# Eight transfers for the maxima's rows, base sums ahead of scatters, and early loads for routing

## What was changed

Each item's rows of the maxima go out in eight transfers of sixteen source partitions and two destination partitions, in place of sixteen with eight and one. The buffers for the inverse sums of the first four chunks and for the attention output of chunk 0 are allocated outside both phases. During the last attention item SyncE stores the inverse sums of the first 28 items, loads the first four chunks' inverses and chunk 0's attention output. Routing then loads only the rest. GpSimd issues `base(c)` ahead of `scatter(c - 2)`, where it came behind `scatter(c - 2)` before (the order was base(c), scatter(c - 1), base(c + 1)).

```diff
     LEAD = 6 * SM_KT
-    MROW_IN = 16 * MROWS * 2 * (P // 32)
+    MROW_IN = 16 * MROWS * (P // 32)
     NIDS = ids_d.shape[0] // P
-    WO, GW, GBI, G2, B2, XN, XB = kept
+    WO, GW, GBI, G2, B2, XN, XB, INVA, OT0 = kept
     NCH, TG, C = len(XN), BANK // P, XN[0].shape[2]
...
                     for a in range(MROWS):
-                        for h in range(2):
-                            row = h * HALF + STACK + a
-                            rows = QS[slot][row:row + 1, :, :].bitcast(F32).rearrange(
-                                "o p (t g i) -> o (p t) g i", g=P // 32, i=32)
-                            j = (a * 2 + h) * PAIRS * QT
-                            for g in range(P // 32):
-                                sp.dma_start(rows[:, :, g, :], MT[s % 2][g * 32 + j:g * 32 + j + PAIRS * QT, :]
-                                             ).then_inc(mrow_in[slot], 16)
+                        rows = QS[slot][STACK + a:STACK + a + HALF + 1:HALF, :, :].bitcast(F32).rearrange(
+                            "h p (t g i) -> h (p t) g i", g=P // 32, i=32)
+                        j = a * 2 * PAIRS * QT
+                        for g in range(P // 32):
+                            sp.dma_start(rows[:, :, g, :], MT[s % 2][g * 32 + j:g * 32 + j + 2 * PAIRS * QT, :]
+                                         ).then_inc(mrow_in[slot], 16)
 
...
                                      ).then_inc(sums_in, 16)
+                    if left == 0:
+                        sp.wait_ge(inverted, 1)
+                        sp.dma_start(rs_d[0:SUMS_KEPT * GH, :], SS[:, :]).then_inc(inv_out, 16)
+                        sp.wait_ge(inv_out, 16)
+                        for g in range(HEADS // GH):
+                            first = g * QC
+                            sp.dma_start(INVA[g * GH:(g + 1) * GH, :, :],
+                                         rs_d[first * GH:(first + QC) * GH, :].rearrange("(c h) q -> h c q", h=GH)
+                                         ).then_inc(inv_out, 16)
+                            raw = oraw_d[first].rearrange("(h r) q -> h r q", r=P // GH)
+                            half = slice((g % 2) * GC, (g % 2 + 1) * GC)
+                            sp.dma_start(OT0[half, g // 2, :], raw[:, 0:HD, :]).then_inc(inv_out, 16)
                     sp.wait_ge(o_sb, i * RING + (s + 3))
...
                 bodies(sp, body)
-                sp.wait_ge(inverted, 1)
-                sp.dma_start(rs_d[0:SUMS_KEPT * GH, :], SS[:, :]).then_inc(inv_out, 16)
-                sp.wait_ge(inv_out, 16)
+                sp.wait_ge(inv_out, 16 + 32 * (HEADS // GH))
                 sp.wait_ge(ids_out, 16)
...
         SS = m.sb("ss", [LATE * GH, BANK])
-        OT = [m.sb(f"ot{c}", [P, KC, BANK]) for c in range(NCH)]
+        OT = [OT0] + [m.sb(f"ot{c}", [P, KC, BANK]) for c in range(1, NCH)]
         SEL = m.sb("sel", [HEADS, KC, P])
-        INV = m.sb("inv", [HEADS, NCH, BANK])
+        INVB = m.sb("inv", [HEADS, NCH - NB, BANK])
         HN = [m.sb(f"hn{n}", [P, TG, C]) for n in range(2)]
...
                     first = (b * GB + g) * NB
-                    sp.dma_start(INV[g * GH:(g + 1) * GH, b * NB:(b + 1) * NB, :],
+                    sp.dma_start(INVB[g * GH:(g + 1) * GH, (b - 1) * NB:b * NB, :],
                                  rs_d[first * GH:(first + NB) * GH, :].rearrange("(c h) q -> h c q", h=GH)
...
                              ).then_inc(sums_in, 16)
-                for g in range(GB):
-                    load_inverses(0, g)
-                load_o(0)
+                load_o(1)
+                load_o(2)
                 for b in range(1, batches):
...
                         load_inverses(b, g)
-                load_o(1)
-                load_o(2)
                 sp.wait_ge(inverted, 1)
                 for i in range(LATE):
-                    sp.dma_start(INV[HEADS - GH:HEADS, NCH - LATE + i, :], SS[i * GH:(i + 1) * GH, :]
+                    sp.dma_start(INVB[HEADS - GH:HEADS, NCH - LATE - NB + i, :], SS[i * GH:(i + 1) * GH, :]
                                  ).then_inc(late_in, 16)
...
                     base(c)
-                    if c >= 1:
-                        scatter(c - 1)
+                    if c >= 2:
+                        scatter(c - 2)
+                scatter(NCH - 2)
                 scatter(NCH - 1)
...
                         pe.wait_ge(scaled, c)
-                    if c == 0:
-                        pe.wait_ge(inv_in, 16 * (GB * batches - 1))
+                    if c == NB:
+                        pe.wait_ge(inv_in, 16 * (GB * (batches - 1) - 1))
                     if c == NCH - LATE:
...
                     for k in range(KC):
-                        mm = pe.matmul(pS[:, k, :], SEL[:, k, :], INV[:, c, :], start=True, stop=True)
+                        inverse = INVA[:, c, :] if c < NB else INVB[:, c - NB, :]
+                        mm = pe.matmul(pS[:, k, :], SEL[:, k, :], inverse, start=True, stop=True)
                     mm.then_inc(s_ps, 1)
...
                 def scale(c):
-                    dve.wait_ge(o_in[c % RING], O_IN * (c // RING + 1))
+                    if c >= 1:
+                        dve.wait_ge(o_in[c % RING], O_IN * (c // RING + (c % RING > 0)))
                     dve.wait_ge(s_ps, c + 1)
...
             XB = [m.sb(f"xb{c}", [P, BANK // P, C]) for c in range(NCH)]
-            kept = WO, GW, GBI, G2, B2, XN, XB
+            INVA = m.sb("inv", [HEADS, NCH // batches, BANK])
+            OT0 = m.sb("ot", [P, C // P, BANK])
+            kept = WO, GW, GBI, G2, B2, XN, XB, INVA, OT0
             phase_attention(nc, parts_d, v_d, oraw_d, rs_d, ids_d, T, x, mv1, rstd1, mo_d, a["wo"], a["bo"],
```

## The program it belongs to

```python
# x: 2 x 2048 tokens of 256 channels; 16 heads of 16; 8 experts
xn = layernorm(x); x = x + mamba(xn) + ffn(xn)
def ffn(x):
    hn = layernorm(x) * ln1_g + ln1_b
    q, k, v = heads(hn @ wq + bq), heads(hn @ wk + bk), heads(hn @ wv + bv)
    o = merge(softmax(q @ k.T / sqrt(16)) @ v)
    x = x + (o @ wo + bo)
    hn2 = layernorm(x) * ln2_g + ln2_b
    idx = argmax(hn2 @ gate_w + gate_b)
    y = relu(hn2 @ w1[e] + b1[e]) @ w2[e] + b2[e]      # of the chosen expert e = idx
    return x + y
```

## Baseline

| what | value |
|---|---|
| median of 3 runs | 3310.65 us (3307.0 to 3314.19) |
| the profiled execution: its own time, its span | 3312.59 us, 3310.9 us |
| busy: PE, DVE, ACT, POOL | 88%, 79%, 52%, 30% |
| L768 DVE reduction of the maxima, x2048 | 1271.3 us busy, 683 ns each |
| DVE idle before L768, for PE's L674 | 197.5 us |
| L674 PE scores for the maxima, x2048 | 759.5 us busy, 499 ns each |
| routing's first and experts' first POOL instruction | 2817.78 us, 2957.87 us |
| mean granted TensorE clock, whole span | 0.929 |

### Its profile

One profiled execution on the slowest core, in us unless ns is written; L12 is line 12 of the kernel. 1 busy time (PEld: TensorE's weight loads), 2 busy tenths in 40 slices (PEclk: granted clock), 3 DMA queues, 4 the chain that ended last, 5 costly groups with the idle time before them and its releaser, 6 DMA issues. The chain is left out here.

```text
span 3310.9 us, 42346 instructions
## 1 busy us (share of the span) xinstructions
PE 2899.2 (88%) x12636; PEld 1377.2 (42%) x12636; DVE 2625.1 (79%) x3755; ACT 1707.4 (52%) x2088; POOL 979.1 (30%) x554
## 2 busy tenths in 40 slices
PE   5778889999899766999999999899989998759998
PEld 3423334344344223333333333333333332548887
DVE  8829999999999995888889888798989994652222
ACT  3435565565565530566667666676767777111111
POOL 3515566556556563010110101101010000243443
PEclk9889999999999886899989999898989999769999
DMA  6721222222222117444553455345543520555663
GB/s 198 197 86 60 75 71 77 83 71 77 73 75 76 63 45 97 66 66 58 81 82 53 67 66 81 59 58 82 69 73 50 63 41 7 103 125 191 207 199 114
DMA packets 210213, 288.62 MB, mean 87 GB/s; under 512 B 117021, under 2 KB 157622, under 8 KB 195532
## 3 DMA queue, kind: packets, MB, share of 16 engines
q1 hardware_dynamic: 198636, 260.23, 37.3%
q0 software_dynamic: 11360, 25.62, 2.6%
HBM read 237.34 MB, written 53.36 MB: 88 GB/s over the span
## 5 line engine op out<-in xcount | busy, mean ns | idle before, releaser
L768 DVE TENSOR_REDUCE attn_mx<-attn_pX 128x1 f32<-128x512 f32 x2048 | 1271.3, 683 | 197.6 <-PE attn_pX L674 197.5
L746 ACT ACTIVATE attn_pr<-attn_pS 128x1024 f32<-128x1024 f32 x1024 | 993.4, 1022 | 537.8 <-PE attn_pS L687 537.1
L674 PE MATMUL attn_pX<-attn_ks,attn_qs 48*128 48x512 f32 x2048 | 759.5, 499 | 76.0 <-DMA attn_vs<-v_d 25.0
L1207 PE MATMUL mamba_pY<-mamba_g,mamba_ident 128*128 128x512 f32 x1024 | 518.8, 654 | 137.0 <-DVE mamba_g L1355 136.9
L674 PEld LDWEIGHTS attn_pX<-attn_ks,attn_qs 48*128 48x128 f32 x2048 | 309.6, 193 | 784.0 <-DVE attn_mx L768 721.2
L1335 DVE TENSOR_TENSOR_SCAN mamba_h<-mamba_pA,mamba_hs,mamba_db 128x512 f32<-128x512 f32 x512 | 616.5, 1262 | 13.0 <-ACT mamba_pA L1057 12.8
L993 POOL TENSOR_TENSOR mamba_db<-mamba_bq,mamba_u 128x2048 f32<-128x2048 f32 x128 | 579.9, 4531 | 61.1 <-DVE mamba_u L1296 61.1
L697 PE MATMUL attn_pO<-attn_pr,attn_vs 128*17 128x512 f32 x4096 | 562.4, 622 | 0.4 <-ACT attn_pr L746 0.4
L1057 ACT ACTIVATE mamba_pA<-mamba_dt,held_an 128x512 f32<-128x512 f32 x512 | 352.6, 692 | 390.2 <-DVE mamba_h L1335 389.8
L687 PE MATMUL attn_pS<-attn_qs,attn_ks 50*128 50x512 f32 x2048 | 478.2, 421 | 52.8 <-DMA attn_qs<-attn_mt 32.5
L1207 PEld LDWEIGHTS mamba_pY<-mamba_g,mamba_ident 128*128 128x128 f32 x1024 | 202.2, 207 | 442.7 <-DVE mamba_g L1355 225.9
(11 more groups left out here) (194 smaller groups left out, 1997.5 us busy)
## 6 DMA issues: line engine op xcount, KB each, us to landing
mamba_bq<-bc_d SPq DMA_DIRECT2D x64, 1024.0 KB, 4.7
attn_ks<-parts_d SPq DMA_DIRECT2D x192, 256.0 KB, 8.8
exp_w<-in_w SPq DMA_DIRECT2D x46, 1024.0 KB, 5.5
attn_vs<-v_d SPq DMA_DIRECT2D x32, 544.0 KB, 15.7
parts_d<-proj_qp SPq DMA_DIRECT2D x32, 512.0 KB, 3.9
attn_qs<-parts_d SPq DMA_DIRECT2D x192, 64.0 KB, 8.2
attn_qs<-attn_mt SPq DMA_DIRECT2D x512, 1.0 KB
oraw_d<-attn_oe SPq DMA_DIRECT2D x32, 256.0 KB, 2.1
```

What stands on the lines that cost most here:

```text
L674: pe.matmul(pX[bank(s, n)][:, :], QS[slot][rows, pair, qt * P:(qt + 1) * P], KS[slot][rows, pair, part * BANK:(part + 1) * BANK], start=Tr ...
L746: act.activation(PR[2 * (kt % 2) + pair][:, :, :], pS[pair][:, :, :], ACT.Exp, scale=HD ** -0.5).then_inc(p_sb, 1)
L768: dve.tensor_reduce(MX[:, col:col + 1], pX[bank(s, n)][:, :], AX.X, ALU.max).then_inc(x_max, 1)
L1207: mm = pe.matmul(pY[j][:, :], ident[:, :], G[k % 2][:, n, :], start=False, stop=(q == NQ - 1 and n == QN - 1))
```

## On the chip

Change in run time: -1.5%.

The changed kernel took 3263.23 us (median of 4 runs, 3258.99 to 3267.13) beside 3312.42 us for the kernel before (4 runs); the ratio is 0.9847, with a 95% interval of 0.983 to 0.9863. The forecast was 3276 us.

A forecast was written before the change was run, and what follows sets the result against it. Inside attention items VectorE and TensorE were taken to pace each other; routing's start was taken as serial. 3310.7 - 20 (transfers) - 10 (routing's start and store) - 7 (base) = 3274, plus 2 for clock: 3276 us, between 3257 and 3297.

The forecast's parts named there:

- Transfers that arrive earlier remove TensorE's waits: Attention items: eight transfers issue in 5.1 us, not 10.2, and land 5 us earlier, more than nearly every TensorE wait.
- About one 683 ns reduction per wait is free already: Attention: VectorE still has finished banks to reduce, so 29 x 0.68 = 20 us of 39 is not gained; about 20 remain.
- The start of routing, 9.5 us: Routing's start: with inverses and first chunk loaded early, the first matmul starts at about 2820, not 2829.3; 9.5 us gained.
- the store of the inverse sums, moved out of the tail: Tail after attention's last output: the inverses' store, issued at 2814.9, leaves it; half a microsecond gained.
- GpSimd's residual addition (base) ahead of the scatters, 7 us: Later routing chunks: five collisions with VectorE's comparison, 2.7 us each; gain 1.1 us per chunk and 1.5 at the end.
- TensorE's projection then binds: Later routing chunks: without the 2.7 us collision TensorE's projection sets the pace, so only 1.1 us per chunk is gained.
- The clock: Whole kernel: a lower granted clock was allowed 2 us, raising 3274 to 3276 us.

## Looking back

### Why the prediction was right on the whole and wrong in three terms

**The outcome.** The forecast was 35 us faster, the measurement 49 us. The main cause is that the rows of the maxima go out in eight transfers: with sixteen put back and the rest of the change kept, the ratio to the kernel before was 0.9959 instead of 0.9847, so the eight account for about 37 of the 49 us (give or take 9). Earlier loads at the start of routing account for some 10 us in the first pair of profiles. Part of the nearness is luck: the transfers, put at 20 us, gave some 17 more, while GpSimd's earlier residual additions, put at 7 us, gave some 3.

**Transfers that arrive earlier remove TensorE's waits: right.** Eight issues of 495 ns take 4.3 us in place of 10.9, and none of TensorE's waits for the rows is left. These came to 39.4 us in 29 records of the kernel before; the prediction read them as 29 item starts. In three items the weight load and the matmul wait side by side and are both counted, so there were 26 starts and some 34 us.

**"About one 683 ns reduction per wait is free already", so 20 us of the 39 were taken off: this step failed.** It spread the waits evenly. They were of two kinds. Call an item the stretch between two transpositions of the maxima; attention has 32. Waits of 0.2 to 0.7 us cost nothing: their items took 43.6 to 44.1 us in both kernels. Waits of 1.9 to 3.4 us came in the items in which GpSimd loads 1 MB, and cost more than their length: in six such items 16.7 us of waiting went with 27.0 us of time. In the one from 1418.9 to 1467.2 us of the kernel before, a wait of 3.42 us left VectorE idle for 3.35 and, after one pair of reductions, another 1.36 us. The windows of that item in the kernel before and in the changed one have the same VectorE work, 40.5 us, in 48.23 and 43.67 us, and a granted clock of 0.96 against 1.00. First the kernel before (length; then PE, PEld, DVE, ACT and POOL busy; granted clock; DMA share; GB/s):

```profile
1418.94:1467.17 48.23, 42.34 (x252) 15.89 (x248) 40.51 (x69) 30.79 (x33) 9.99 (x6) 0.96 0.52 81
```

Then the changed kernel:

```profile
1418.18:1461.85 43.67, 41.14 (x252) 15.74 (x248) 40.44 (x69) 30.79 (x33) 9.99 (x6) 1.00 0.58 90
```

From 1430 to 1440 us, the stretch with the wait, the granted clock was 0.83, so part of it ran at the lower of the two levels: the first pair of score matmuls behind the 3.42 us in which TensorE had done nothing took 0.80 us, where such a pair took 0.39 at 1438.1 us. The chain of scores, exponentials and values also has to fill again; what each of the two cost was not taken apart. In the last item, with no maxima left to hide behind, a wait of 4.54 us cost all of itself and more: that item and its tail fell by 6.3 us, and with sixteen transfers put back 5.5 us of it returned.

**What made the waits long** the prediction had not looked for. Moving GpSimd's loads to mid-item, with all sixteen transfers kept, brought the six items from 289.7 to 269.9 us and the kernel to a ratio of 0.9942; the 7 us that are missing there went to casts on VectorE that the moved GpSimd work held up. Moving the loads right onto the eight transfers cost nothing. So it was the meeting of the last transfers with a 1 MB load just when no slack was left.

The DMA packets in the traces show the delay and the slack. In eight ordinary items of the kernel before, the last packet of the sixteen transfers starts 11.8 to 12.3 us after the transposition, and the first score matmul follows 0.44 us later. With eight transfers the last packet starts at 5.3 to 5.6 us, and that matmul comes at 11.9 to 12.2: before, there was no slack at all, now there are some 6 us. In the eight items with loads the last packet of the sixteen started only 13.3 to 14.6 us after the transposition; in the item above it started at 1433.53, among 256 packets of 4 KB that moved the loads from 1429.92 to 1433.68. With the loads moved to mid-item it started 11.8 us after the transposition again in seven of these items and 12.5 us in the eighth.

The Trainium skill's page "DMA: Bandwidth & Descriptors" (Queues, rings and completion order) says that the increment of a transfer's semaphore lands only after all earlier writes of the same DMA engine, across its queues. The trace shows that this order is not the main part of the delay: in that item the last data packet itself started 2.8 us later than the usual 11.8 (0.5 us of it because the issues took 11.36 us there instead of 10.88), and TensorE went on 0.87 us after it instead of 0.44, which leaves 0.4 us for the order or anything else. Why the data packets fell behind the loads' packets was not tested.

**The start of routing, 9.5 us: right.** From routing's first POOL instruction to the first matmul the time fell from 11.5 to 1.9 us, to the first residual addition from 23.5 to 12.9. Not all of it always reached the end of routing: in the later session, waits for attention output of up to 10.9 us took a part back. For the store of the inverse sums, moved out of the tail, the prediction had 0.5 us; in the last item and its tail 6.3 - 5.5 = 0.8 us are left for it.

**GpSimd's residual addition (base) ahead of the scatters, 7 us: too much.** In the kernel before it ran beside VectorE's comparison, which took 2.90 us instead of 0.19. That collision went away as forecast, and the small operation after the statistics pays 0.4 us. TensorE's projection then binds, as the prediction had said, but it leaves less than was reckoned: the chunks that took 12.5 us became 11.1 and 12.5 by turns, and from the first residual addition to the last it was 84.2 us before and 81.0 after. Nothing came at the end of routing, where 1.5 us had been expected (32.5 and 33.2 us from the last addition to the experts). With the old order put back alone, the kernel's ratio was 0.9835 (0.9806 to 0.9865) beside 0.9847 with the whole change: no gain of the order is shown in the kernel's time, and one of 3 us would not show there.

On why the two collide: the Trainium skill's page "SBUF — State Buffer" (SBUF: two separate sides) says that a GpSimd operation that reads SBUF and a VectorE operation with two SBUF inputs, or one in a mode that takes two ports for one input, exclude each other for a whole instruction, and that the one that starts first gets the ports. The trace agrees on the exclusion: the comparison of 2.90 us, with two such inputs, ended 0.06 us after the GpSimd addition beside it, and the small operation of 0.58 us, with one tensor input, ended 0.02 us after it in the changed kernel, while the statistics kept their 1.40 us. It does not show the order: VectorE's comparison is recorded as starting 0.48 us before the addition, and it still ended after it.

**The clock: wrong sign.** 2 us were allowed for a lower granted clock; its mean over the span rose from 0.929 to 0.940.

### What to carry over

A sum of waits hides its kinds: list each wait with the length of the period around it, and look for what else runs in the periods that are long. Where short waits leave a period's length unchanged, they are worth nothing; where a wait empties a pipeline, it is worth more than its length. Small transfers that something waits for need several us to spare: with that, a bulk load right across them did no harm here.

### What the runs showed of the hardware

- A transfer of twice the size took less time to issue: 2 KB over two destination partitions 495 ns, 1 KB over one 635 ns. The number of DMA packets fell by 210213 - 206629 = 3584. The Trainium skill's page "DMA: Bandwidth & Descriptors" (Why a DMA increments its semaphore by 16 and not by 1) says that a transfer runs on the largest number of engines, up to 16, that divides the outermost sizes over 1 on both sides, and that each of these adds a completion of its own. By it, as an estimate, the old transfers use 8 engines and the new ones 2, so 512 x (8 + 8) packets become 256 x (16 + 2), which is 3584 fewer: the trace agrees, and an old transfer shows 8 packets of 128 bytes and 8 of 4 there, a new one 16 and 2. That fewer engines also shorten the issue was not tested.
- The queue of SyncE can fall far behind in routing: a load issued at 2823.8 us was still awaited at 2864.9, and the four issues of the next one took 19.1 us. What holds it up was not tried. VectorE waited 10.9 us for such loads in one run, 7.0 and 0.35 in two others with the same routing code, so routing's gain varied: 12.9 us in the first pair of profiles, and 6.5 to 8.1 between the runs of the second session (144.6 us with the old routing, 136.5 to 138.1 with the new).
- Every fourth item, where the hardware loop starts over, took 48.7 to 55.2 us in place of 43.7, in both kernels. Why was not looked into. These items differ from run to run by some us: with item 0 the seven sum to 352 to 369 us in the six profiles.

Profile lines that count the packets, of the kernel before and of the changed one:

```profile
DMA packets 210213, 288.62 MB, mean 87 GB/s; under 512 B 117021, under 2 KB 157622, under 8 KB 195532
```

```profile
DMA packets 206629, 288.61 MB, mean 89 GB/s; under 512 B 113437, under 2 KB 154038, under 8 KB 191948
```
